# Gathering the column-tile matmuls of both attention stages of an early-fusion transformer kernel

## The chip, the cores and the metric

The kernel runs on 1 core of one Trainium2 chip, in a single launch. The metric is device time in microseconds (us). The median of 3 runs of the kernel before is 2841.33 us (2840.21 to 2851.71).

## What is computed

Sixteen elements of 165 tokens (a class token, 36 image patches, 128 text tokens) with 256 features go through four layers in float32. Each layer is `h = h + attn(layernorm(h))`, then `h = h + ffn(layernorm(h))`. The change touches the mixing part of layer 1 and of layer 3, two attentions with 16 heads of width 16. Cut to what matters:

```python
# layer 1: rotary embedding on q and k, no mask
q, k, v = ((x @ w.T).reshape(b, s, 16, 16) for w in (w_q, w_k, w_v))
att = softmax(einsum('bqhd,bkhd->bhqk', rope(q), rope(k)) / 4)
y = einsum('bhqk,bkhd->bqhd', att, v).reshape(b, s, 256) @ w_o.T
# layer 3: keys and values from a latent, causal, one rotary term for all heads
c_kv = x @ W_kv_down
k, v, q = c_kv @ W_k_up, c_kv @ W_v_up, x @ W_q
scores = (q.k per head + rope(x @ W_q_rope).rope(c_kv @ W_k_rope)) / sqrt(16 + 32)
y = softmax(causal(scores)) v, then @ W_o3
```

## The kernel before

Each attention is a block of its own in which every engine runs its own program, and semaphores order them. Both go through the 16 elements one after the other, software-pipelined over neighbouring elements. The 165 tokens are cut into QT = (83, 82). What the texts call a **visit** is a run of matmuls on TensorE (PE) that use 32 columns of the array each and write to 32 of the 128 PSUM partitions, so that up to four of them (heads `j`, at partitions `32*j`) lie side by side: a column tile.

**First attention** (`attention`, lines 1076 to 1456). An element `b` has NS = 8 steps `i`. In loop round `b`, step `i`, PE issues in this order: `scores` (L1204) of element b+1 at even `i`; `shifted` (L1234) of element b, the transposed scores with the maxima taken off; a projection (`q` at step 0, `k` at 2, `v0` at 4, `v1` at 6, L1154 and L1181) of element b+2; at steps 1 and 5 `turn_maxima` (L1188), a transpose of the maxima. The column-tile work stands at three places: `outputs(b, 0)` at step 7, `outputs(b-1, 1)` at step 1 (L1248, 16 matmuls each, 32 passes in the trace, since a float32 matmul is two) and `sums(b-1)` at step 3 (L1258, 32 matmuls, which add up the softmax's denominators). ScalarE (ACT) takes the exponential of each `shifted` block (L1348); `shifted` of the next step waits for it, since both use the one PSUM tile `pt`. VectorE (DVE) takes the maxima of each `scores` block (`largest`, L1416); `scores` waits for the `largest` before it, since there is one tile `ps`. DVE also rotates q and k (L1367 to L1375), subtracts the turned maxima (`subtract_maxima`, L1424, whose end also frees the tile `px` for the next projection), and at step 4 divides the outputs by the sums (`normalize`, L1432 to L1437). DVE runs these in program order. `outputs` of the next element waits for `normalize` (`o_ready`).

**Second attention** (`causal_attention`, L1485 to L1886, called for layer 3). An element has NS = 12 steps, 6 head groups of 3, 3 and 2 heads for each half of the queries (q = 0: steps 0 to 5, q = 1: steps 6 to 11). In step `i` of element `p`, PE issues `scores` (L1642), what stands in the table `AT` for this step (projections of element p+1, among them `qr` L1597 and `kr` L1593, the rotary parts, each as two products of 32 output features; and `o1`, `o0`, which spread the inverse sums, L1631), then `turn` of step i-2 (transposes of the probabilities, L1656), then `outputs` of step i-4 (the value products, L1674, one visit in every step). For q = 0 a head needs one matmul (2 passes), for q = 1 two (4 passes), and heads 3 and above wrap around to column tiles already used. ACT and DVE copy the transposes out to `pT`, which has 3 buffers; DVE adds the mask term (L1848), takes maxima (L1852), and evacuates projections; it fetches the next element's input `xs` (L1795) at the start of a period, behind all its work of the period before. `ckv` (L1589), the first projection, waits for that fetch.

## Time and profile before

| | |
|---|---|
| median of 3 runs | 2841.33 us |
| the profiled execution: its own time / its span | 2842.97 / 2841.2 us |
| PE / DVE / ACT / POOL busy over the span | 2513.1 (88%) / 1368.7 (48%) / 979.8 (34%) / 591.3 (21%) us |
| granted TensorE clock, mean over the span | 0.924 |
| first attention: first projection to last `normalize` | 970.8 to 1321.9 us |
| second attention: first projection to last normalization | 2188.3 to 2600.5 us |

The two attentions take some 760 us of the 2841. The rest (patch embedding, a mixer, a state-space scan, four mixtures of experts) isn't touched. A profile's row of PE names the line, the tiles, rows*columns of the array in use and how many passes are merged into one row. PE is pipelined: its next row may begin before the last one ends, so intervals between starts are what counts.

### The profile page before, as it was taken

Reading aid. Unit: us, or ns where it says so; the run is one execution under the profiler, and the core shown is the slowest. Engines: PE = TensorE matmul, PEld = TensorE weight load, DVE = VectorE, ACT = ScalarE, POOL = GpSimd, SP = SyncE. Lnnn points to the kernel's source line nnn. Section 1 sums busy time; section 2 is a strip of 40 time slices with the busy share of each in tenths; the row PEclk is TensorE's granted clock in tenths of the full one; section 3 lists DMA queues with packets and bytes.
Section 4 is the critical chain, followed back from the end, with each engine's and each line's share of the span. In section 5 each row is a group of like instructions: output and inputs, shape, how many; then the busy total and the mean of one; then the engine's idle time right before and its main releaser. Section 6 shows DMA issues by size and latency. Waiting matters only on the chain. (4 is left out here: it accounts for less than half of the span.)

```text
span 2841.2 us, 55853 instructions
## 1 busy us (share of the span) xinstructions
PE 2513.1 (88%) x17720; PEld 2000.0 (70%) x17721; DVE 1368.7 (48%) x3646; ACT 979.8 (34%) x3075; POOL 591.3 (21%) x578
## 2 busy tenths in 40 slices
PE   5899999789999499998799889699994999999597
PEld 3466767689999366666788557699993666666596
DVE  6566664511111477663566631311114888887411
ACT  2311211124334133331222334143342766665132
POOL 2000001223333132320000320133331222222132
PEclk9899999789999699996899869699997999999598
DMA  5000000443222200000100030333222000001552
GB/s 143 5 0 0 0 0 14 161 133 82 35 37 32 60 2 2 2 2 1 45 0 0 4 97 27 116 96 98 37 34 62 2 0 0 0 0 38 173 156 59
DMA packets 86042, 124.48 MB, mean 44 GB/s; under 512 B 15384, under 2 KB 70807, under 8 KB 85887
## 3 DMA queue, kind: packets, MB, share of 16 engines
q1 hardware_dynamic: 62654, 93.60, 10.8%
q0 software_dynamic: 22640, 29.17, 6.4%
q8 instruction: 64, 1.05, 0.2%
q10 hardware_dynamic: 640, 0.30, 0.1%
q14 instruction: 44, 0.35, 0.0%
HBM read 94.23 MB, written 33.60 MB: 45 GB/s over the span
## 5 line engine op out<-in xcount | busy, mean ns | idle before, releaser
L2428 ACT ACTIVATE ffn_hid<-ffn_ph,ffn_b 128x128 f32<-128x128 f32 x872 | 320.2, 367 | 493.1 <-PE ffn_ph L2408 433.4
L2408 PEld LDWEIGHTS ffn_ph<-ffn_xbT,moe_w 128*128 128x128 f32 x3488 | 411.9, 194 | 11.0 <-issue 5.5
L2408 PE MATMUL ffn_ph<-ffn_xbT,moe_w 128*128 128x128 f32 x3488 | 412.9, 277 | 4.3 <-DVE ffn_xbT L2441 2.7
L2415 PE MATMUL ffn_py<-moe_w,ffn_hid 128*128 128x256 f32 x1744 | 394.5, 379 | 0.0
L2415 PEld LDWEIGHTS ffn_py<-moe_w,ffn_hid 128*128 128x128 f32 x1744 | 322.9, 190 | 39.3
L2377 POOL DMA_INDIRECT hd_dram<-ffn_yb,ffn_put x109 | 173.2, 1589 | 338.5 <-DVE ffn_yb L2453 338.5
L2368 POOL DMA_INDIRECT ffn_xb<-xnd_dram,ffn_take x115 | 119.5, 1039 | 425.6 <-DVE ffn_take L2458 223.9
L1765 ACT ACTIVATE attn_pr<-attn_sc,attn_nb 82x165 f32<-82x165 f32 (+1 forms) x512 | 198.7, 389 | 21.1 <-PE attn_pt L1656 15.8
L2449 DVE TENSOR_TENSOR ffn_ya<-ffn_py,moe_b 128x256 f32<-128x256 f32 x109 | 46.3, 424 | 329.2 <-PE ffn_py L2415 329.2
L2441 DVE COPY ffn_xbT<-ffn_pt 128x256 f32<-128x256 f32 x112 | 47.5, 424 | 320.2 <-PE ffn_pt L2399 318.2
L1348 ACT ACTIVATE attn_pT<-attn_pt 82x660 f32<-82x660 f32 (+1 forms) x128 | 91.7, 717 | 188.5 <-PE attn_pt L1234 188.5
L1642 PE MATMUL attn_ps<-attn_km,attn_qT 128*82 128x495 f32 (+3 forms) x384 | 151.4, 476 | 1.7 <-issue 1.7
L1416 DVE TENSOR_REDUCE attn_mz<-attn_ps 83x8 f32<-83x1320 f32 x64 | 97.9, 1530 | 81.4 <-PE attn_ps L1204 78.9
L2520 PE MATMUL ffn_ph<-xT,moe_up 128*128 (+1 forms) x528 | 123.8, 371 | 13.1 <-DVEq L2547 13.1
L868 PE MATMUL mix_pf<-mix_v,mixer_fm 82*110 82x384 f32 (+3 forms) x384 | 129.4, 485 | 0.8 <-DVE mix_m L944 0.8
L2530 PE MATMUL ffn_py<-moe_down,ffn_hid 128*120 128x256 f32 x528 | 129.2, 379 | 0.7 <-DVE h L2562 0.7
L2520 PEld LDWEIGHTS ffn_ph<-xT,moe_up 128*128 128x128 f32 x528 | 101.7, 193 | 23.2 <-issue 13.2
L1234 PE MATMUL attn_pt<-attn_qp,attn_kp 32*82 32x165 f32 (+1 forms) x1024 | 104.2, 323 | 7.7 <-ACT attn_pT L1348 7.7
L1848 DVE TENSOR_TENSOR attn_sc<-attn_ps,attn_rm 83x249 f32<-83x249 f32 (+1 forms) x192 | 95.2, 496 | 32.4 <-PE attn_ps L1642 25.9
L2543 ACT ACTIVATE ffn_hr<-ffn_ph 128x240 f32<-128x240 f32 x132 | 48.8, 370 | 175.5 <-PE ffn_ph L2520 158.5
L726 POOL TENSOR_TENSOR h<-h,mixer_bias 120x256 f32<-120x256 f32 x22 | 15.6, 721 | 445.7 <-issue 445.7
L557 PE MATMUL ln_tp<-ident,ln_xn 120*128 120x120 f32 x176 | 39.6, 356 | 77.7 <-DVE ln_xn L547 75.6
(315 smaller groups left out, 4329.2 us busy)
## 6 DMA issues: line engine op xcount, KB each, us to landing
moe_w<-in_W_dram SPq DMA_DIRECT2D x48, 1024.0 KB, 7.8
hd_dram<-h SPq DMA_DIRECT2D x6, 720.0 KB, 4.8
xnd_dram<-layer_xn SPq DMA_DIRECT2D x6, 720.0 KB, 6.7
hd_dram<-h SPq DMA_DIRECT2D x6, 600.0 KB, 4.2
xnd_dram<-layer_xn SPq DMA_DIRECT2D x6, 600.0 KB, 4.1
moe_b<-in_b_dram SPq DMA_DIRECT2D x24, 128.0 KB, 8.8
h<-hd_dram SPq DMA_DIRECT2D x4, 720.0 KB, 7.2
out_dram<-hd_dram SPq DMA_DIRECT2D x1, 2640.0 KB, 10.7
```

Of the source, the lines that this page charges most:

```text
L868: last = nc.tensor.matmul(pf[j + c * pair][0:rows, 0:HC], fm[0:m, q, j * FA:j * FA + rows], v[0:m, s, q, c * HC:(c + 1) * HC], start=(q == ...
L1234: last = nc.tensor.matmul(pt[0:w, j, a * W:(a + 1) * W], kp[rows, b % 3, t, a, k0:k0 + w], qp[rows, b % 3, t, a, f:N], start=not causal, s ...
L1416: nc.vector.tensor_reduce(mz[0:m, b % 2, q, t, :].rearrange("p (j c) -> p j c", c=32)[:, :, 0:32:16], src, AX.X, ALU.max).then_inc(mx_done, 1)
L1642: nc.tensor.matmul(ps[i % 3][0:m, 0:n * SEEN[q]], qT[s][:, k, t0:t0 + m], km[s][:, k, h0:h0 + n, 0:SEEN[q]], start=True, stop=True).then_i ...
L1765: last = nc.scalar.activation(pr[0:m, i % 2, h, 0:W], src, ACT.Exp, bias=nb[0:m, q, hh:hh + 1], scale=scale, accum_out=sm[0:m, q, hh:hh + 1])
L2368: pool.indirect_dma_start(xb[:, :], None, core.xnd, bass.IndirectOffsetOnAxis(ap=take[:, 0:1], axis=0), bounds_check=T - 1, oob_is_err=Fal ...
L2377: pool.indirect_dma_start(core.hd, bass.IndirectOffsetOnAxis(ap=put[:, 0:1], axis=0), yb[:, :], None, bounds_check=T + SB - 1, compute_op= ...
L2408: last = nc.tensor.matmul(ph[m % 4][:, 0:SB], w1[s][:, k, m * P:(m + 1) * P], xbT[:, k, :], start=(k == 0), stop=(k == KD - 1))
L2415: last = nc.tensor.matmul(py[:, 0:D], hid[:, m, :], w2[s][:, m, :], start=(m == 0), stop=(m == KF - 1))
L2428: nc.scalar.activation(hid[:, m, :], ph[m % 4][:, 0:SB], func, bias=b1[:, ds((WS * i + s) * KF + m, 1)]).then_inc(h_ready, 1)
L2520: last = nc.tensor.matmul(ph[m % 4][:, 0:PAIR], up[:, k, m * P:(m + 1) * P], xT[:, k, ds(g * PAIR, PAIR)], start=(k == 0), stop=(k == KD - 1))
L2530: last = nc.tensor.matmul(py[(2 * e + j) % 3][0:TT, 0:D], hid[s][:, m, j * TT:(j + 1) * TT], down[:, m, :], start=(m == ms[0]), stop=(m == ...
```

## The change

In the first attention `outputs(b-1, 0)`, `outputs(b-1, 1)` and `sums(b-1)` stand one behind the other at step 1, ahead of `turn_maxima`, and `normalize` moves from step 4 to step 5, behind `subtract_maxima`. In the second, `outputs` handles two steps at once, in odd steps only (steps i-5 and i-4), `pT` has 4 buffers instead of 3, and within a pair the matmuls of the two steps are mixed in three of four cases. Beside that, the two 32-feature products of `kr` and of `qr` become one with 64 features: their second half is then read by DVE from partitions 32 to 63, and the table `sin` is held there.

```diff
+                        if i == 1 and exists(b - 1):
+                            outputs(b - 1, 0)
+                            outputs(b - 1, 1)
+                            sums(b - 1)
                         if i in TURNS and exists(b + 1 - TURNS[i]):
                             turn_maxima(b + 1 - TURNS[i], TURNS[i])
-                        if i == 7 and exists(b):
-                            outputs(b, 0)
-                        if i == 1 and exists(b - 1):
-                            outputs(b - 1, 1)
-                        if i == 3 and exists(b - 1):
-                            sums(b - 1)
...
-                        if i == 4 and exists(b - 1):
+                        if i == 5 and exists(b - 1):
                             normalize(b - 1)
...
-            self.sin = self.buffer("sin", [DR, N], a["sin3"])
+            self.sin = self.buffer("sin", [2 * DR, N], (lambda b: b[DR:2 * DR, :], a["sin3"]))
...
-        pT = r.sb("pT", [Q0, 3, 3, 2, 84])
+        pT = r.sb("pT", [Q0, 4, 3, 2, 84])
...
-                        for e in range(2):
-                            last = nc.tensor.matmul(bank[0:DR, e * N:(e + 1) * N], wkr[:, 0, e, :], ckv[:, :], start=True, stop=True)
+                        last = nc.tensor.matmul(bank[0:2 * DR, 0:N], wkr[:, 0, :, :].rearrange("p e d -> p (e d)"), ckv[:, :], start=True, stop=True)
...
-                        for e in range(2):
-                            for k in range(KD):
-                                last = nc.tensor.matmul(bank[0:DR, e * N:(e + 1) * N], wqr[:, k, e, :], xs[s][:, k, :],
-                                                        start=(k == 0), stop=(k == KD - 1))
+                        for k in range(KD):
+                            last = nc.tensor.matmul(bank[0:2 * DR, 0:N], wqr[:, k, :, :].rearrange("p e d -> p (e d)"), xs[s][:, k, :],
+                                                    start=(k == 0), stop=(k == KD - 1))
...
                     if q == 0:
-                        pe.wait_ge(early_read, NG * b + i + 1)
+                        pe.wait_ge(early_read, NG * b + i + 2)
                     else:
-                        pe.wait_ge(t_read, NG * b + i - NG + 3)
-                    for kt in KTS[q]:
+                        pe.wait_ge(t_read, NG * b + i - NG + 4)
+                    both = [(kt, u) for kt in KTS[q] for u in (i, i + 1)] if g % 3 == 0 or g == 4 else [(kt, u) for u in (i, i + 1) for kt in KTS[q]]
+                    for kt, u in both:
...
-                                                    v[s][0:w, kt, k * PAIRS + j, x, :], pT[0:w, i % 3, h, kt, 0:m],
+                                                    v[s][0:w, kt, k * PAIRS + j, x, :], pT[0:w, u % 4, h, kt, 0:m],
...
-                        late(p, before, s, i, outputs, 4)
+                        if i % 2:
+                            late(p, before, s, i, outputs, 5)
...
-                    nc.vector.tensor_tensor(rr[:, 1, :], bank[0:rows_, N:2 * N], sin[:, :], ALU.mult).then_inc(pj_read, 1)
+                    nc.vector.tensor_tensor(rr[:, 1, :], bank[rows_:2 * rows_, 0:N], sin[rows_:2 * rows_, :], ALU.mult).then_inc(pj_read, 1)
```

Lines below L1276 move up by 2 to 4 in the changed kernel. On PE, in the first attention, steps 0 to 4 of one element stand in this order before (`shifted` of L1234 of step 1 is the row behind the q projection, `pick` are the sums):

```order
L1154 MATMUL attn_px<-xT,attn1r_wq 128x165 x4
L1234 MATMUL attn_pt<-attn_qp,attn_kp 83x165 x4
L1188 MATMUL attn_px<-ident,attn_mz 128x83
L1188 MATMUL attn_px<-ident,attn_mz 128x82
L1248 MATMUL attn_po<-attn_pT,attn_v 32x165 x16
L1204 MATMUL attn_ps<-attn_km,attn_qc 82x330 x4
L1234 MATMUL attn_pt<-attn_qp,attn_kp 82x165 x4
L1154 MATMUL attn_px<-xT,attn1r_wk 128x165 x4
L1234 MATMUL attn_pt<-attn_qp,attn_kp 82x165 x4
L1258 MATMUL attn_po<-attn_pT,attn1r_pick 32x165 x32
L1204 MATMUL attn_ps<-attn_km,attn_qc 83x330 x4
L1234 MATMUL attn_pt<-attn_qp,attn_kp 83x165 x4
```

and so in the changed kernel, from the same q projection on:

```order
L1154 MATMUL attn_px<-xT,attn1r_wq 128x165 x4
L1234 MATMUL attn_pt<-attn_qp,attn_kp 83x165 x4
L1248 MATMUL attn_po<-attn_pT,attn_v 32x165 x32
L1258 MATMUL attn_po<-attn_pT,attn1r_pick 32x165 x32
L1188 MATMUL attn_px<-ident,attn_mz 128x83
L1188 MATMUL attn_px<-ident,attn_mz 128x82
L1204 MATMUL attn_ps<-attn_km,attn_qc 82x330 x4
L1234 MATMUL attn_pt<-attn_qp,attn_kp 82x165 x4
L1154 MATMUL attn_px<-xT,attn1r_wk 128x165 x4
L1234 MATMUL attn_pt<-attn_qp,attn_kp 82x165 x4
L1204 MATMUL attn_ps<-attn_km,attn_qc 83x330 x4
L1234 MATMUL attn_pt<-attn_qp,attn_kp 83x165 x4
```

The three visits are one block now, ahead of the turn; nothing stands between `shifted` of step 3 and the `scores` of step 4 any longer.

On DVE, in the first attention, from the `largest` of step 4 to that of step 6 (`mz` is `largest`, `rc` to `oT` are `normalize`, `qp` is `subtract_maxima`), before:

```order
L1416 TENSOR_REDUCE attn_mz<-attn_ps 83x8
L1432 RECIPROCAL attn_rc<-attn_po 128x165
L1434 STREAM_SHUFFLE attn_bc<-attn_rc 128x165
L1435 STREAM_SHUFFLE attn_bc<-attn_rc 128x165
L1437 TENSOR_TENSOR attn1r_oT<-attn_po,attn_bc 128x2x165
L1424 SCALAR_TENSOR_TENSOR attn_qp<-attn_px,attn1r_mrow,attn_qp 128x165 x2
L1416 TENSOR_REDUCE attn_mz<-attn_ps 82x8
```

and in the changed kernel:

```order
L1414 TENSOR_REDUCE attn_mz<-attn_ps 83x8
L1422 SCALAR_TENSOR_TENSOR attn_qp<-attn_px,attn1r_mrow,attn_qp 128x165 x2
L1430 RECIPROCAL attn_rc<-attn_po 128x165
L1432 STREAM_SHUFFLE attn_bc<-attn_rc 128x165
L1433 STREAM_SHUFFLE attn_bc<-attn_rc 128x165
L1435 TENSOR_TENSOR attn1r_oT<-attn_po,attn_bc 128x2x165
L1414 TENSOR_REDUCE attn_mz<-attn_ps 82x8
```

The four rows of `normalize` moved behind the subtraction and now stand directly ahead of the `largest` of step 6.

On PE, in the second attention (steps 3 to 6 of the last element, where fewer projections stand between), before:

```order
L1642 MATMUL attn_ps<-attn_km,attn_qT 83x249
L1656 MATMUL attn_pt<-ident,attn_pr 83x83 x2
L1674 MATMUL attn_po<-attn_pT,attn_v 32x83 x3
L1642 MATMUL attn_ps<-attn_km,attn_qT 83x166
L1656 MATMUL attn_pt<-ident,attn_pr 83x83 x3
L1674 MATMUL attn_po<-attn_pT,attn_v 32x83 x3
L1642 MATMUL attn_ps<-attn_km,attn_qT 82x495
L1656 MATMUL attn_pt<-ident,attn_pr 83x83 x3
L1674 MATMUL attn_po<-attn_pT,attn_v 32x83 x2
```

and in the changed kernel:

```order
L1638 MATMUL attn_ps<-attn_km,attn_qT 83x249
L1652 MATMUL attn_pt<-ident,attn_pr 83x83 x2
L1638 MATMUL attn_ps<-attn_km,attn_qT 83x166
L1652 MATMUL attn_pt<-ident,attn_pr 83x83 x3
L1672 MATMUL attn_po<-attn_pT,attn_v 32x83 x6
L1638 MATMUL attn_ps<-attn_km,attn_qT 82x495
L1652 MATMUL attn_pt<-ident,attn_pr 83x83 x3
```

Two visits of 3 value products each became one of 6, behind every other turn.

## Rows read from the trace of the kernel before

**Rows 1.** Windows: stretch, us; busy us of each engine; PEclk is granted clock
```profile
1100.00:1119.60 19.60, 18.35 (x254) 12.85 (x252) 13.59 (x24) 6.62 (x12) 5.62 (x6) 1.00 0.01 2
1270.00:1280.00 10.00, 8.11 (x146) 5.86 (x146) 4.00 (x5) 3.08 (x5) 0.00 (x0) 1.00 0.01 2
1285.00:1290.00 5.00, 4.89 (x48) 2.95 (x48) 0.45 (x1) 0.77 (x2) 0.00 (x0) 0.50 0.01 3
2195.00:2205.00 10.00, 8.26 (x38) 5.05 (x36) 6.26 (x17) 3.58 (x14) 4.46 (x2) 0.83 0.00 1
2396.60:2421.80 25.20, 23.75 (x212) 15.49 (x212) 20.89 (x63) 17.39 (x82) 5.98 (x4) 1.00 0.00 0
2414.60:2424.20 9.60, 9.24 (x86) 5.72 (x86) 9.17 (x26) 6.49 (x32) 0.62 (x1) 1.00 0.00 0
```

**Rows 2.** Timeline of PE, one steady element of the first attention: start, us, row
```profile
1110.48 1.34 PE L1248 MATMUL attn_po<-attn_pT,attn_v 83*32 83x165 f32 x32
1111.76 0.80 PE L1204 MATMUL attn_ps<-attn_km,attn_qc 32*83 32x330 f32 x8
...
1114.35 0.79 PE L1234 MATMUL attn_pt<-attn_qp,attn_kp 32*83 32x165 f32 x8
...
1117.09 0.80 PE L1204 MATMUL attn_ps<-attn_km,attn_qc 32*82 32x330 f32 x8
...
1119.68 0.79 PE L1234 MATMUL attn_pt<-attn_qp,attn_kp 32*82 32x165 f32 x8
1120.41 2.47 PE L1258 MATMUL attn_po<-attn_pT,attn1r_pick 83*32 83x165 f32 x64
1122.81 0.80 PE L1204 MATMUL attn_ps<-attn_km,attn_qc 32*83 32x330 f32 x8
1123.43 0.73 PE L1234 MATMUL attn_pt<-attn_qp,attn_kp 32*83 32x165 f32 x8
...
1125.11 0.79 PE L1234 MATMUL attn_pt<-attn_qp,attn_kp 32*83 32x165 f32 x8
1125.85 0.35 PE L1188 MATMUL attn_px<-ident,attn_mz 83*128 83x83 f32 x2
...
1126.75 0.77 PE L1234 MATMUL attn_pt<-attn_qp,attn_kp 32*82 32x165 f32 x8
1128.36 1.09 PE L1181 MATMUL attn_px<-attn1r_wv,xT 128*82 128x256 f32 x4 [0.84 <-DVEq L1428]
...
1130.10 1.34 PE L1248 MATMUL attn_po<-attn_pT,attn_v 83*32 83x165 f32 x32
```

**Rows 3.** Timeline of DVE in the same stretch: normalize, subtraction, maxima
```profile
1105.57 1.18 DVE L1432 RECIPROCAL attn_rc<-attn_po 128x165 f32<-128x165 f32 x1
...
1107.94 0.69 DVE L1424 SCALAR_TENSOR_TENSOR attn_qp<-attn_px,attn1r_mrow,attn_qp 128x165 f32<-128x165 f32 x2
1108.77 1.53 DVE L1416 TENSOR_REDUCE attn_mz<-attn_ps 82x8 f32<-82x1320 f32 x1
```

**Rows 4.** Timeline of PE, steady elements of the second attention
```profile
2384.35 0.34 PE L1674 MATMUL attn_po<-attn_pT,attn_v 83*32 83x83 f32 x6
2384.62 0.52 PE L1642 MATMUL attn_ps<-attn_km,attn_qT 128*83 128x166 f32 x2
...
2396.60 0.49 PE L1674 MATMUL attn_po<-attn_pT,attn_v 83*32 83x82 f32 x12 [0.49 <-DVE attn3r_oT L1835]
2397.02 0.79 PE L1642 MATMUL attn_ps<-attn_km,attn_qT 128*82 128x330 f32 x2
...
2400.24 0.82 PE L1589 MATMUL attn_pj<-attn_xs,attn3r_wkvd 128*128 128x165 f32 x4 [1.01 <-DVE attn_xs L1795]
...
2402.42 1.31 PE L1597 MATMUL attn_pj<-attn_xs,attn3r_wqr 128*32 128x165 f32 x8
2403.66 0.52 PE L1656 MATMUL attn_pt<-ident,attn_pr 82*83 82x82 f32 x4
```

**Rows 5.** Timeline of PE near the first attention's end: a visit of 32 passes
```profile
1286.14 2.43 PE L1248 MATMUL attn_po<-attn_pT,attn_v 83*32 83x165 f32 x32
```

More of the change, by code:

```diff
@@ L1662, in outputs @@
                     t0, m = QT[q]
-                    k, h0, n = GROUPS[g]
                     if g == 0:
@@ L1666, in outputs @@
                     if q == 0:
-                        pe.wait_ge(early_read, NG * b + i + 1)
+                        pe.wait_ge(early_read, NG * b + i + 2)
                     else:
-                        pe.wait_ge(t_read, NG * b + i - NG + 3)
-                    for kt in KTS[q]:
+                        pe.wait_ge(t_read, NG * b + i - NG + 4)
+                    both = [(kt, u) for kt in KTS[q] for u in (i, i + 1)] if g % 3 == 0 or g == 4 else [(kt, u) for u in (i, i + 1) for kt in KTS[q]]
+                    for kt, u in both:
                         w = QT[kt][1]
+                        k, h0, n = GROUPS[STEPS[u][1]]
                         for h in range(n):
@@ L1674, in outputs @@
                             last = nc.tensor.matmul(po[32 * j:32 * j + 32, k * N + t0:k * N + t0 + m],
-                                                    v[s][0:w, kt, k * PAIRS + j, x, :], pT[0:w, i % 3, h, kt, 0:m],
+                                                    v[s][0:w, kt, k * PAIRS + j, x, :], pT[0:w, u % 4, h, kt, 0:m],
                                                     start=(x == 0 and kt == 0), stop=(x == 1 and kt == KTS[q][-1]))
-                    if g == NG - 1:
+                    if g == NG - 2:
                         last.then_inc(o_done, 1)
@@ L1705, in _ @@
                 each_period(pe, period)
-                outputs(B - 1, 1, NS - 4)
                 for i in (NS - 2, NS - 1):
                     turn(B - 1, 1, i)
-                    outputs(B - 1, 1, i - 1)
-                outputs(B - 1, 1, NS - 1)
+                    outputs(B - 1, 1, NS - 4 if i == NS - 2 else NS - 2)
                 spread_inverses(B, B - 1, "o1")
@@ L1750, in turned @@
                     src = pt[i % 2][0:Q0, 0:n * 168].rearrange("p (h k m) -> p h k m", h=n, k=2)
-                    nc.scalar.activation(pT[0:Q0, i % 3, 0:n, 0, 0:Q0], src[:, :, 0, 0:Q0], ACT.Copy).then_inc(early_read, 1)
+                    nc.scalar.activation(pT[0:Q0, i % 4, 0:n, 0, 0:Q0], src[:, :, 0, 0:Q0], ACT.Copy).then_inc(early_read, 1)
                 def sequence(b):
@@ L1862, in turned @@
                         src = pt[i % 2][0:w, 0:n * 168].rearrange("p (h k m) -> p h k m", h=n, k=2)
-                        last = nc.vector.tensor_copy(pT[0:w, i % 3, 0:n, kt, 0:m], src[:, :, kt, 0:m])
+                        last = nc.vector.tensor_copy(pT[0:w, i % 4, 0:n, kt, 0:m], src[:, :, kt, 0:m])
                     last.then_inc(t_read, 1)
```

## Prediction

> **What bounds the kernel now.** I looked first at which engine fills the two stretches that the change touches, then at PE's timeline in one steady element of each, then at DVE's. In the first attention an element takes 1130.10 - 1110.48 = 19.62 us, of which PE is busy 18.35 and DVE 13.59 [rows 1, 2]: PE is the bound, with one wait of 0.84 us in it for DVE's subtraction [rows 2]. In the second an element takes 25.2 us, PE is busy 23.75, DVE 20.89, ACT 17.39 [rows 1]. That looks like PE too, but the load isn't even: in the 9.6 us from 2414.6, which are mostly steps 7 to 11, DVE is busy 9.17 [rows 1], and the first projection of the next element waits 1.01 us for DVE's fetch, which stands behind all of that [rows 4]. So PE time saved in the last five steps of an element mostly turns into waiting; saved in the first seven it counts.
>
> **What a visit costs.** In the first attention 64 passes of column-tile work take 1122.81 - 1120.41 = 2.40 us from start to the next block's start and 32 passes take 1.28 [rows 2]. So 32 passes are 1.12, and 0.16 is a fixed price of leaving. Entering costs 0.73 from the `shifted` ahead (1119.68 to 1120.41), the 0.74 that a step to a turn also takes (1125.11 to 1125.85) [rows 2]. In the second attention a visit of 6 passes takes 0.27, one of 12 takes 0.42 [rows 4]: the added 0.15 is two more passes on the same column tile, the fixed part 0.12. Its entering price has no row of its own; it lies between 0 and the 0.16 of leaving, and I take 0.15 for entering plus the slower first weight load of the `scores` behind it. The Trainium skill (TensorEngine Tiling (Array Packing), Key Properties) says that changing the tiling mode drains TensorE. If each change cost a full tail of a pass, about 0.2 us by the busy times that overlap in rows 2, the second attention's sum below would be some 0.5 us larger per element; the rows show less.
>
> **First attention.** PE's path from `scores` of step 0 to the turn of step 5 takes 1125.85 - 1111.76 = 14.09 us now [rows 2]. Three things change in it.
> - From `shifted` 1 to `scores` of step 2 it was 1117.09 - 1114.35 = 2.74. It becomes 0.73, the merged visit of 0.16 + 4 x 1.12 = 4.64, and the turn, 0.3: 5.67, so +2.93. Whatever waiting lay ahead of the turn is covered by the visit.
> - From `shifted` 3 to `shifted` 4 it was 1123.43 - 1119.68 = 3.75. Without the sums the pair is held apart only by the exponential between them, as steps 5 and 6 are: 1126.75 - 1125.11 = 1.64 [rows 2]. So -2.11.
> - The new path is 14.09 + 2.93 - 2.11 = 14.91.
>
> From the turn of step 5 on, PE alone would need 0.90 to `shifted` 6 (1126.75 - 1125.85), 0.7, the v projection's 1.02 without its wait of 0.84, and 0.65 from `shifted` 7 to the next `scores`, together 3.3: a period of 18.2 us and 1.4 gained, 22 us over the stage. But the next `scores` waits for the `largest` of step 6, since there is one `ps`, and that now stands behind the moved `normalize`. DVE's chain from the same turn: the turn 0.35, subtraction 0.69 and 0.14 to the next row, `normalize` 1107.94 - 1105.57 = 2.37, `largest` 1.53 [rows 2, 3], two handovers of about 0.06: 5.2 us. The period becomes 14.91 + 5.2 = 20.1 us, with PE idle 1.9 us ahead of every `scores` of step 0. That is +0.5 an element, 15 periods +7.5. At the end, where PE waits for exponentials (8.11 busy of 10 us [rows 1]), the separate visits filled such waits and now don't: estimated +2. Together +9.5. DVE's load isn't the cause, 13.59 of 19.6 us; its order is.
>
> **Second attention.** `qr` falls from 8 passes to 4 and `kr` from 4 to 2. Eight take 2403.66 - 2402.42 = 1.24 us [rows 4], 0.14 a pass without the ends, so 6 passes save 0.85. Of the visits, three pairs with q = 0 cost 0.42 instead of 2 x 0.27, saving 0.12 each, and three with q = 1 cost 0.70 instead of 0.84, 0.14 each; all six also save 0.15 of entering, 1.7 together. PE loses 2.5 us of work an element. What reaches the period is what lies in steps 0 to 6: the 0.85, two q = 1 pairs (0.58) and one and a half q = 0 pairs (0.40), 1.8. Against it, outputs of the even step come one step later and the inverse sums, made by DVE and spread by POOL, don't come sooner, so that `o1` starts to wait; I lay 0.6 on it. I take 1.2 of 25.2, over 16 elements -19. Ends: 2.5 (-40) if DVE follows PE, 0.5 (-8) if its chain holds the whole period. The rotation's read from partitions 32 to 63, the `sin` table and the fourth buffer cost nothing: same sizes and counts on DVE.
>
> **The clock.** In the steady elements the granted clock is 1.00 [rows 1]. At the first attention's end, after a stretch with 8.11 of 10 us busy, it is 0.50, 1.2 instead of 2.4 GHz, and a visit's busy time goes from 1.34 to 2.43 [rows 1, 2, 5]. There PE has no projections left, only `shifted`, `scores` and visits, and waits nearly a fifth of the time. The changed kernel has such a stretch in every element: `shifted` 7, 1.9 us idle, `scores`, `shifted` 0, less busy than the one that preceded the fall. The mean of 0.83 in a stretch of 10 us at the second attention's start [rows 1] is 3.4 us at the lower level, after PE had waited; so a dip can be short, and costs half its length where PE is the bound. I expect it in part of the elements: 3 to 6 dips of 3.4 to 10 us, 1.7 to 5 each, +14 as an estimate. In the second attention the wait at the fetch grows to 1.6 us and a dip or so may come too, +2. The skill (TensorE: Matmul & The Clock Gate, A second HAM failure mode) tells of a kernel whose clock oscillates because TensorE idles briefly between groups of matmuls; the rows at the first attention's end agree.
>
> **Sum.** +9.5 - 19 + 14 + 2 = +6.5 on the profiled execution's 2842.97 (span 2841.2), 2849.5; that execution lies 1.6 above the median, so 2848.
>
> **Rivals.**
> - *The clock holds.* Idle of 1.9 us per element is too little to lower it. For it: a wait of 0.84 in every element today, and 6% idle, at 1.00 [rows 1, 2]. Against: the fall at 81% busy. Then +9.5 - 19 = -9.5: 2832.
> - *The clock falls and stays* (slower). At 0.50 an element of the first attention is bound by PE twice over, and the column-tile block, now 4.6 us in one piece, doesn't bring it back: from 1285 to 1290 PE is busy 4.89 of 5 us, with a visit in it, and the clock stays at 0.50 [rows 1, 5]. It decides from about 45 us spent at half clock on: half of that, 22, with the 9.5 outweighs the 19 by over 0.5%. With 100 us at half clock: +50 + 9.5 - 19 = +40, 2880.
> - *DVE isn't in the way.* If `normalize` overlaps with what PE does, because the 5.2 us chain is shorter than its rows or the turn comes sooner, the first attention gains up to 22: -22 - 19 = -41; with a third of the gain, 2815. Against it: DVE takes its rows in program order.
> - *The gathering does nothing*, as the price of a visit lies in its passes: then only `kr` and `qr` are left, and the DVE chain: +9.5 - 8, no change. I count it to the forecast.
>
> **Chances.** Forecast (2838 to 2860) 0.44, clock holds (2826 to 2838) 0.26, clock stays low (2860 to 2890) 0.14, DVE out of the way (2805 to 2826) 0.16. What a measurement of this kernel can tell is about 0.5%, 14 us. Faster by more than that (below 2827): 0.18. Slower (above 2855.5), a fourth of the forecast's share and all of the low clock's: 0.25. Within: 0.57. The range leaves out the outer parts of the last two: 2818 to 2874.
>
> **What would show it.** First attention: period near 20.1 us at full clock; PE's `scores` of step 0 waiting about 1.9 us for the `largest`; the wait for the subtraction gone; `largest` of step 6 directly behind `normalize`; a granted clock below 1.00 between 1000 and 1280 us. Second: period near 24.0, `ckv` waiting some 1.6 us, a pair at 0.42 and 0.70. It would be wrong if the `scores` of step 0 doesn't wait, if the clock row stays at 1.00, or if the second attention's period falls by over 2 us or not at all.

## The result, and the profile after

The changed kernel takes 2886.77 us, the median of 4 runs (2869.54 to 2892.43), against 2841.14 for the kernel before: a ratio of 1.014, 95% interval 1.0108 to 1.0173. It is slower, and lies above 2874, the end of the predicted range. Here and below a kernel's runs are compared only where they lie within 1.5% of its fastest, which leaves out three runs of one kernel. The profiled execution took 2892.43 us (span 2890.6), 49.5 more than that of before, at a mean granted clock of 0.902 instead of 0.924. The page's line of busy times hardly moved:

```profile
PE 2532.7 (88%) x17624; PEld 2030.1 (70%) x17625; DVE 1368.2 (47%) x3646; ACT 980.9 (34%) x3075; POOL 591.6 (20%) x578
```

PE is busy 19.6 us longer, although it has less to do; DVE and ACT as before. The two stages, measured from the first projection to the last `normalize` in each trace, with the time that PE's clock spent at its lower level (1.2 GHz) inside them. The period is the time from an element to the next; a dip is a stretch at the lower level:

| stage of the profiled execution | before | changed |
|---|---|---|
| first attention, us (of it at half clock) | 351.6 (54.4) | 408.5 (153.9) |
| its period where the clock is full | 19.61 | 20.35 |
| second attention, us (of it at half clock) | 412.5 (9.7) | 403.6 (41.8) |
| its period where the clock is full | 25.26 | 24.02 |

So the first attention lost 56.9 us, the second gained 8.9, and the rest of the kernel is 1.4 longer. Windows of the changed kernel's trace (stretch; busy time of PE, PEld, DVE, ACT, POOL; granted clock): the first attention's middle, one undisturbed element, one dip, the stage's end, an element of the second attention.

```profile
1000.00:1250.00 250.00, 226.91 (x2690) 160.97 (x2686) 148.40 (x259) 72.72 (x132) 64.03 (x68) 0.87 0.01 2
1169.00:1189.35 20.35, 18.11 (x254) 13.13 (x255) 13.69 (x25) 6.61 (x12) 5.62 (x6) 1.00 0.01 2
1124.70:1145.20 20.50, 20.50 (x186) 14.49 (x186) 5.71 (x9) 2.15 (x3) 2.21 (x2) 0.50 0.00 1
1315.80:1377.60 61.80, 51.00 (x530) 33.18 (x526) 13.48 (x27) 10.76 (x15) 0.00 (x0) 0.50 0.00 1
2396.00:2420.00 24.00, 21.20 (x206) 14.45 (x206) 20.70 (x63) 17.31 (x83) 5.97 (x4) 1.00 0.00 0
```

Against 1.00 in the steady elements of before [rows 1] the mean clock over 250 us is 0.87. In the undisturbed element PE is busy 18.11 of 20.35 us, less than the 18.35 of before in a longer element. On PE, from the turn of step 5 to that of step 1, it reads:

```profile
1171.42 0.35 PE L1188 MATMUL attn_px<-ident,attn_mz 83*128 83x83 f32 x2
...
1174.05 0.79 PE L1234 MATMUL attn_pt<-attn_qp,attn_kp 32*82 32x165 f32 x8
1176.72 0.80 PE L1204 MATMUL attn_ps<-attn_km,attn_qc 32*83 32x330 f32 x8 [1.88 <-DVE attn_mz L1414]
1177.32 0.76 PE L1234 MATMUL attn_pt<-attn_qp,attn_kp 32*83 32x165 f32 x8
...
1179.32 0.79 PE L1234 MATMUL attn_pt<-attn_qp,attn_kp 32*83 32x165 f32 x8
1180.04 2.47 PE L1248 MATMUL attn_po<-attn_pT,attn_v 83*32 83x165 f32 x64
1182.33 2.44 PE L1258 MATMUL attn_po<-attn_pT,attn1r_pick 83*32 83x165 f32 x64
1184.70 0.36 PE L1188 MATMUL attn_px<-ident,attn_mz 83*128 83x83 f32 x2
```

and on DVE, from the subtraction to the `largest` of step 6, on which the `scores` at 1176.72 wait:

```profile
1171.82 0.69 DVE L1422 SCALAR_TENSOR_TENSOR attn_qp<-attn_px,attn1r_mrow,attn_qp 128x165 f32<-128x165 f32 x2 [0.88 <-PE attn_px L1188]
1172.65 1.19 DVE L1430 RECIPROCAL attn_rc<-attn_po 128x165 f32<-128x165 f32 x1
...
1174.51 0.50 DVE L1435 TENSOR_TENSOR attn1r_oT<-attn_po,attn_bc 128x330 f32<-128x330 f32 x1
1175.05 1.53 DVE L1414 TENSOR_REDUCE attn_mz<-attn_ps 82x8 f32<-82x1320 f32 x1
```

These answer to [rows 2] and [rows 3]. The value products and sums stand together and take 1184.70 - 1180.04 = 4.66 us (predicted 4.64). `normalize` stands between the subtraction and the `largest`, and `scores` waits 1.88 us (predicted 1.9). Two elements earlier the same rows read:

```profile
1124.66 1.41 PE L1204 MATMUL attn_ps<-attn_km,attn_qc 32*83 32x330 f32 x8 [1.89 <-DVE attn_mz L1414]
...
1130.91 4.63 PE L1248 MATMUL attn_po<-attn_pT,attn_v 83*32 83x165 f32 x64
...
1142.76 2.55 PE L1154 MATMUL attn_px<-xT,attn1r_wk 128*128 128x165 f32 x8
...
1145.27 0.51 PE L1204 MATMUL attn_ps<-attn_km,attn_qc 32*83 32x330 f32 x2
```

The wait is the same, 1.89 us, but the `scores` behind it take 1.41 us instead of 0.80 and the value products 4.63 instead of 2.47: the clock fell as the wait ended, and it came back 20.5 us later, at the end of the k projection. Between 1000 and 1300 us there are eight such dips, which start at 1032.5, 1059.8, 1100.8, 1124.7, 1155.4, 1216.8, 1240.7 and 1271.5 and last 17.1, 3.4, 6.8, 20.5, 3.4, 6.8, 20.5 and 3.4 us, 81.9 in all. Each starts during one of these waits or within 1.9 us of its end. There are twelve such waits in that stretch, so four of them passed without a dip.

The second attention, PE, rows that answer to [rows 4]: a pair of visits with 24 passes, the first projections, `o1`, a pair with 12 passes.

```profile
2402.76 0.76 PE L1672 MATMUL attn_po<-attn_pT,attn_v 83*32 83x82 f32 x24
2403.46 0.65 PE L1638 MATMUL attn_ps<-attn_km,attn_qT 128*83 128x249 f32 x2
2405.83 0.82 PE L1587 MATMUL attn_pj<-attn_xs,attn3r_wkvd 128*128 128x165 f32 x4 [1.73 <-DVE attn_xs L1792]
...
2407.44 0.78 PE L1593 MATMUL attn_pj<-attn_xs,attn3r_wqr 128*64 128x165 f32 x4
2408.15 0.52 PE L1652 MATMUL attn_pt<-ident,attn_pr 82*83 82x82 f32 x4
...
2412.15 0.64 PE L1627 MATMUL attn_pj<-ident,attn_rx 82*128 82x82 f32 x4 [0.84 <-POOL attn_rx L1727]
...
2415.71 0.48 PE L1672 MATMUL attn_po<-attn_pT,attn_v 83*32 83x83 f32 x12
2416.12 1.06 PE L1638 MATMUL attn_ps<-attn_km,attn_qT 128*82 128x495 f32 x2
```

The pairs cost 0.70 and 0.41 us to the next start (predicted 0.70 and 0.42), `qr` costs 0.71 instead of 1.24. Two waits grew or are new: `ckv` 1.73 for the fetch, `o1` 0.84 for POOL.

### The profile page after: what moved, and what is told of

Read it like the earlier page. It is cut to its first block and busy times, and to the rows that moved or that the text cites. A ratio compares the mean times of both kernels' runs of the same rounds, so it can differ in the third digit from the quotient of the medians.

```text
span 2890.6 us, 55661 instructions
## 1 busy us (share of the span) xinstructions
PE 2532.7 (88%) x17624; PEld 2030.1 (70%) x17625; DVE 1368.2 (47%) x3646; ACT 980.9 (34%) x3075; POOL 591.6 (20%) x578
## 5 line engine op out<-in xcount | busy, mean ns | idle before, releaser
L1234 PE MATMUL attn_pt<-attn_qp,attn_kp 32*82 32x165 f32 (+1 forms) x1024 | 116.6, 350 | 14.4 <-ACT attn_pT L1346 14.4
L1234 PEld LDWEIGHTS attn_pt<-attn_qp,attn_kp 32*82 32x82 f32 (+1 forms) x1024 | 80.2, 169 | 60.1 <-issue 28.2
```

Source lines behind the costliest of these rows:

```text
L1234: last = nc.tensor.matmul(pt[0:w, j, a * W:(a + 1) * W], kp[rows, b % 3, t, a, k0:k0 + w], qp[rows, b % 3, t, a, f:N], start=not causal, s ...
```

## The experiments

All ratios are to the kernel before, run beside it on the same chip. The theory was that the pause of 1.9 us ahead of the `scores` of step 0 lowers the clock. The first rival was that the long block of column-tile work does it, the second that PE's busy share over the whole element does.

**Either half alone.** First the changed first attention with the second attention of before.

> The changed first attention with the second as before. If the loss lies wholly in the first attention and each stage stands for itself: first attention 408 us as in the changed kernel (351.6 before), second 412.5, total about 2841 + 57 = 2898, with a granted clock below 1.00 in several stretches between 985 and 1320 us. If the two stages' changes act on each other (the later stage's gain comes only with the earlier change): the total would be near the changed kernel's 2887.

Measured: 2890.82 us (2886.27 to 2893.22), ratio 1.0166 (1.0129 to 1.0203). The first attention took 399.5 us with 137.2 at half clock (408 expected), the second 412.0. Four elements passed at 20.35 us before the first dip, at 1112.5; then the dips were 6.8, 20.5 and 3.4 us long, and the same three again 116 us later, as in the changed kernel from 1100.8 on. Then the second attention alone.

> The changed second attention with the first as before. Period 24.0 us at full clock instead of 25.26, so up to 16 x 1.24 = 20 us less; of this the dips of the granted clock that the changed kernel's trace shows in this stage take 5 to 10 back. Total 2821 to 2833. Rival (the stage is held by VectorE, not by TensorE's clock): the gain is the same 9 us as in the changed kernel, without any dip: 2832.

Measured: 2832.0 us (2821.02 to 2844.27), ratio 0.9952 (0.9927 to 0.9978). Second attention 396.4 us with 21.0 at half clock, period 24.0; first 348.9. The product of the two ratios is 1.0117, inside the interval of both together: the halves add up, and the whole loss lies in the first.

**Take the wait away, keep the gathered block.** The changed kernel, with `normalize` where DVE has time:

```diff
-                        if i == 5 and exists(b - 1):
+                        if i == 7 and exists(b - 1):
                             normalize(b - 1)
```

> The changed kernel with normalize of the first attention at step 7, behind the largest of step 6, so that the scores of step 0 no longer wait for it. Theory (the clock falls because TensorE idles 1.9 us there): period 18.3 to 18.6 us, granted clock 1.00 in nearly all of 1000 to 1280 us, first attention about 335 us, total 2805 to 2818. Rival (the gathered block of 4.7 us on a column tile, or steps without a visit, lower the clock by themselves): the wait is gone but the dips stay, first attention 375 us or more, total 2850 or more.

Measured: 2827.52 us (2823.38 to 2834.6), ratio 0.994 (0.992 to 0.996). The window of 250 us and a piece of an element on PE:

```profile
1000.00:1250.00 250.00, 240.25 (x3322) 172.69 (x3318) 178.42 (x318) 87.85 (x159) 75.26 (x80) 1.00 0.01 2
```

```profile
1217.77 0.51 PE L1234 MATMUL attn_pt<-attn_qp,attn_kp 32*82 32x165 f32 x4
1218.06 0.51 PE L1204 MATMUL attn_ps<-attn_km,attn_qc 32*83 32x330 f32 x2
1218.12 0.45 PE L1234 MATMUL attn_pt<-attn_qp,attn_kp 32*82 32x165 f32 x4
1218.37 0.75 PE L1204 MATMUL attn_ps<-attn_km,attn_qc 32*83 32x330 f32 x6
1219.47 0.80 PE L1234 MATMUL attn_pt<-attn_qp,attn_kp 32*83 32x165 f32 x8 [0.35 <-ACT attn_pT L1346]
```

The wait for the `largest` is gone, the clock holds at 1.00, and there is no dip from 1000 to 1259 us although the block of 128 passes stands in every element. That refutes the first rival: the block alone doesn't do it. The period is 18.83 us, 0.78 less than before, not quite the 18.3 to 18.6 expected: two waits of 0.35 us for ACT are left, of which the last row shows one. At the stage's end, from 1259.7 on, the clock is still low, so the stage took 350.8 us, only 0.8 less than before, where about 335 was expected; the kernel's 2827.52 lies above the expected 2805 to 2818 for the same reason.

**Make the wait without gathering anything.** The kernel before, with nothing changed but the place of `normalize`:

```diff
-                        if i == 4 and exists(b - 1):
+                        if i == 7 and exists(b - 1):
                             normalize(b - 1)
```

> The kernel before with only normalize of the first attention moved to step 7; nothing is gathered. outputs(b, 0) of step 7 then waits about 1.7 us for it in every element. Theory (an idle TensorE of nearly 2 us an element lowers the clock, whatever the order of the column-tile work): period 20.4 at full clock and dips of the granted clock in the steady elements, first attention 365 to 380 us, total 2855 to 2870. Rival (it takes the gathered block): no dip before 1280 us, 15 x 0.8 = 12 us more, total 2853 at most.

Measured: 2962.68, 2950.66, 2860.14 and 2949.98 us. The run at 2860.14 is the only one to compare. It lies 11.7 us above the 2848.47 of the kernel before, which is what the rival gives for the waits by their length alone (15 x 0.8 = 12), though it also lies in the theory's 2855 to 2870. Its mean granted clock is 0.922, inside the 0.919 to 0.927 of the runs of before. In that run, then, the wait cost nothing through the clock, as far as the totals tell; it has no trace. The other three have 0.883 to 0.889, and the trace is that of 2962.68. In it PE waits ahead of `outputs` of step 7, since `normalize` frees their bank; a row of it, and the stretch of the longest dip:

```profile
1057.45 2.20 PE L1248 MATMUL attn_po<-attn_pT,attn_v 83*32 83x165 f32 x32 [1.75 <-DVE attn1r_oT L1437]
```

```profile
1081.60:1283.00 201.40, 201.40 (x1498) 127.99 (x1488) 79.87 (x139) 38.52 (x69) 33.72 (x36) 0.50 0.00 1
```

In this execution six dips in the steady elements start at a wait of 1.64 to 1.75 us, with all visits where they were. The longest lasts 201.4 us, with PE busy all the time, and the first attention takes 469.1 us, 311.2 of it at half clock. What sends an execution of this kernel one way or the other isn't known. So the run doesn't settle whether the wait without the gathered block makes the loss of the changed kernel. That the clock can fall in the order of before is shown further down, by the kernel with the pairs alone.

**Keep the wait, give PE something to do in it.** The changed kernel, with five matmuls ahead of the waiting `scores` whose result nobody reads:

```diff
+                def filler(n):
+                    for _ in range(n):
+                        nc.tensor.matmul(px[:, 336:336 + N], wq[:, 0, 0:P], x_of(0, 0), start=True, stop=True)
...
+                        if i == 0 and not causal and exists(b - 1) and exists(b + 2):
+                            pe.wait_ge(px_read, taken["q", b + 2])
+                            filler(5)
```

> The changed kernel, normalize still at step 5, so the `scores` of step 0 still wait 1.9 us for VectorE. In that wait TensorE now does five matmuls (10 passes, about 1.4 us) whose result nobody reads, into the unused end of the projections' bank. They add work to an already too long element and take away nothing that was waited for. Theory (the idle time of 1.9 us in each element is what makes the clock fall): the dips of the steady elements go, the period stays at 20.3 to 20.5 us, the first attention takes 352 to 366 us instead of 408.5 with at most 80 us at half clock (its end, where there are no projections, still falls), and the kernel comes to 0.990 to 1.003 of the kernel before. Rival (the dips come from the gathered block of column-tile work, or from the shape of the order, and the idle time has nothing to do with them): the dips stay where they are, six or more in the steady elements, and the kernel stays at 1.012 to 1.020 of the kernel before or a little above for the added work.

Measured: 2851.66 us (2849.69 to 2855.6), ratio 1.0016 (0.9991 to 1.0041).

```profile
1173.37 1.67 PE L1265 MATMUL attn_px<-xT,attn1r_wq 128*128 128x165 f32 x10
1175.31 0.80 PE L1204 MATMUL attn_ps<-attn_km,attn_qc 32*83 32x330 f32 x8 [0.28 <-DVE attn_mz L1421]
```

```profile
1000.00:1250.00 250.00, 241.99 (x3196) 178.90 (x3197) 167.77 (x294) 81.61 (x148) 70.28 (x75) 1.00 0.01 2
```

Nothing that was late comes sooner: the `scores` still start when the `largest` is done, 0.28 us behind the filler, and the period is still 20.35. But the clock is 1.00, the twelve periods from 1028.8 us on lie between 20.34 and 20.38, and the kernel is level with before instead of 1.4% above. The first attention takes 371.9 us, a little above the 352 to 366 expected: its last three periods take 66.6 us, 60.2 of it at half clock. The filler is work on all 128 rows; whether work on 32 rows, like that of the `scores`, would do as well isn't shown.

**Keep the wait, add work elsewhere.** Filling the wait also raised PE's busy share. To tell the two apart, forty such matmuls ahead of the k projection, far from the wait, which bring the busy share of an element to that of before:

```diff
+                        if i == 2 and not causal and exists(b - 1) and exists(b + 2):
+                            pe.wait_ge(px_read, taken["k", b + 2])
+                            for _ in range(40):
+                                nc.tensor.matmul(px[:, 336:336 + N], wq[:, 0, 0:P], x_of(0, 0), start=True, stop=True)
```

> The changed kernel with added work of TensorE whose result nobody reads, as in the run that filled the wait, but away from the wait: 40 matmuls (80 passes, about 11.1 us) ahead of the k projection of step 2. The pause of 1.9 us ahead of the `scores` of step 0 stays as it is, while TensorE's busy share of an element rises from 0.89 (18.1 of 20.35 us) to about 0.93 (29.2 of 31.4), which is the share of the kernel before. Theory (the pause itself lowers the clock): at full clock the period is 31.3 to 31.6 us with a wait of 1.8 to 1.9 us in each, and there are still at least three dips between 1000 and 1400 us, with 30 us or more at half clock in the steady elements. Rival (it was the busy share of the whole element): no dip in the steady elements, every period 31.3 to 31.6. The time of the kernel is of no interest here: about 13 x 11.1 = 145 us above the changed kernel for the added work.

Measured: 3071.32 us, ratio 1.078 (1.0697 to 1.0863).

```profile
1239.18 1.41 PE L1204 MATMUL attn_ps<-attn_km,attn_qc 32*83 32x330 f32 x8 [1.88 <-DVE attn_mz L1418]
```

```profile
1225.00:1237.00 12.00, 11.65 (x99) 8.84 (x99) 5.97 (x14) 3.69 (x8) 3.42 (x4) 1.00 0.00 0
```

The wait is still 1.88 us, and the `scores` behind it take 1.41 us again, although PE is busy 11.65 of the 12 us that end just ahead of the wait, at a granted clock of 1.00. There are eleven dips between 1044 and 1475 us, eight of them 17.1 or 20.5 us long; one period, 31.57 us, passed at full clock. The rival of the busy share falls. The fall comes with the pause, however much PE has to do elsewhere in the element.

**A shorter pause.** The changed kernel with `normalize` at step 4 (`i == 5` becomes `i == 4` in the line above).

> The changed kernel with normalize of the first attention one step earlier (step 4 instead of 5), so that it stands ahead of the last subtraction on VectorE. By the timetable of VectorE the `scores` of step 0 are then no longer the ones that wait; the projection v1, whose bank the last subtraction frees, waits 1.2 to 1.3 us instead, period 19.8 to 20.0. Theory (a pause of TensorE of 1.9 us next to a thinly filled stretch lowers the clock, and a shorter one with dense work on both sides does not, or seldom): 0 to 4 dips in the steady elements, first attention 346 to 358 us, kernel 0.988 to 0.998 of the kernel before. Rival (any pause above one us does it): six or more dips, first attention above 380 us, kernel above 1.005.

Measured: 2839.68 us (2831.2 to 2845.59), ratio 0.996 (0.9939 to 0.998).

```profile
1166.83 1.09 PE L1181 MATMUL attn_px<-attn1r_wv,xT 128*82 128x256 f32 x4 [0.94 <-DVEq L1426]
```

```profile
1000.00:1250.00 250.00, 231.14 (x3132) 163.66 (x3125) 172.37 (x302) 84.76 (x155) 73.16 (x78) 1.00 0.01 2
```

PE waits 0.94 us at the v projection (1.2 to 1.3 expected) instead of 1.88 at `scores`, and the clock stays at 1.00, with no dip before the stage's end; period 19.84. The stage took 363.3 us, above the 346 to 358 expected, again through its last elements. This doesn't make a pause of that length safe, as the kernel with the pairs alone shows next; and since the pause moved too, its length and what stands beside it aren't told apart.

**The second attention in two pieces.** The kernel before with `kr` and `qr` merged and nothing else, and with the outputs paired and nothing else.

> The kernel before with one half of the second attention's change: the rotary projections kr and qr merged (6 passes of 128 rows instead of 12 of 32 columns each), outputs still step by step. The first attention is that of before: 350 to 353 us, period 19.6. Theory (the two halves add up on TensorE's path): period of the second attention 24.7 to 24.8 us instead of 25.26 at full clock, the stage 404 to 407 us instead of 412.5, kernel 0.996 to 0.999 of the kernel before. Rival (the gain of both together comes from the paired outputs alone and the rotary projections lie beside a wait): period 25.1 to 25.3, stage 411 to 413.

> The kernel before with the other half of the second attention's change: the outputs of two steps at a time, rotary projections as before. First attention 350 to 353 us. Theory (the halves add up): period of the second attention 24.4 to 24.5 us, the stage 399 to 403 us with at most 25 us at half clock, kernel 0.994 to 0.998 of the kernel before; with the run of the rotary projections alone the two savings (0.5 and 0.8 us) make up the 1.24 us of both together. Rival (the pairs only move work to where it is waited for, and the rotary merge carried it): period 25.0 to 25.3.

Measured: rotary merge alone 2834.72 us (2826.57 to 2854.15), ratio 0.9958 (0.9931 to 0.9985), period 24.83, stage 404.4; pairs alone 2838.9 us (2835.09 to 2850.46), ratio 0.9948 (0.993 to 0.9965), period 24.38, stage 409.5 with 34.1 at half clock, more than the 25 expected, much of it in dips of 3.4 us. The first attention is that of before in both. With the rotary merge alone it took 347.3 us. With the pairs alone it took 361.9 us where 350 to 353 was expected, for its clock fell in a steady element, at a pause of 0.85 us:

```profile
1067.98 1.98 PE L1181 MATMUL attn_px<-attn1r_wv,xT 128*82 128x256 f32 x4 [0.85 <-DVEq L1428]
```

```profile
1068.00:1078.20 10.20, 10.20 (x68) 6.67 (x68) 3.06 (x2) 1.87 (x4) 0.00 (x0) 0.50 0.00 0
```

The v projection takes 1.98 us instead of 1.09 and the period 24.44 instead of 19.61. The last kernel below, again with the order of before, has the same fall of 10.2 us at a pause of 0.85, from 1072.1 us on. The other three traces with that order (before, second half alone, rotary merge alone) have none. So a pause of 0.85 us in every element brought two falls in five traces of some thirteen such pauses each, where one of 1.88 us brought eight in twelve.

The periods of the second attention give -0.43 and -0.88 us an element, together -1.31, against -1.24 for both: they add up but for 0.07. That the merge saves PE 0.78 us and the period only 0.43 is told by PE's waits from 2280 to 2560 us in its trace (us in total, times, the longest):

```profile
PE attn_pj L1589 <- DVE attn_xs L1793: 11.1, 11, 1.0
PE attn_pj L1629 <- POOL attn_rx L1728: 5.0, 12, 0.5
PE attn_po L1672 <- DVE attn3r_oT L1833: 4.7, 11, 0.5
```

The row of `o1` in a steady element waits 0.47 us for POOL there; in the trace of before it has no such wait.

**The wait at the fetch, and the end of the first attention.** Three kernels, the first with `normalize` at step 7 and the copy of the next element's input made by GpSimd, ahead of its other work:

```diff
+                        fetch(2 * i + (s + 2), s)
                         widen(2 * i + s, 1)
...
-                    if exists(p + 1):
-                        fetch(p + 1, 1 - s)
```

> The changed kernel with normalize of the first attention at step 7, and in the second attention the copy of the next element's input (VectorE, 0.32 us, at the start of a period) is made by GpSimd some steps earlier. In the run with normalize at step 7 alone TensorE waits 1.7 us for that copy in every period of 24.0 us. Theory (the copy comes late, the way past it is free): the wait at the ckv projection goes, VectorE has 0.3 us less to do, period of the second attention 22.5 to 23.3 us, the stage 380 to 390 us, kernel 0.984 to 0.991 of the kernel before. Rival (VectorE, busy 0.86 of the time there, is late for the next thing instead): the 1.7 us come back at the scores or the turns, period 23.5 to 24.0, kernel 0.992 to 0.995.

Measured: 2810.58 us (2804.33 to 2812.32), ratio 0.9871 (0.9847 to 0.9896). The waits of PE in the same stretch of its second attention:

```profile
PE attn_pj L1627 <- POOL attn_rx L1727: 13.3, 12, 1.2
PE attn_pt L1652 <- ACT attn_pr L1769: 5.8, 13, 0.9
```

The 1.7 us for the fetch are gone. Some 0.7 of them come back: the wait for POOL's `widen` is 13.3 / 12 = 1.1 us instead of 0.8, and one of 5.8 / 13 = 0.45 for ACT is new. The period is 23.04 us on average instead of 24.0, the stage 381.1. In the second of these kernels filler also stands where the first attention has no projections left:

```diff
+                def filler(b, i):
+
+                    pe.wait_ge(px_read, free[b, i])
+                    for _ in range(3):
+                        nc.tensor.matmul(px[:, 336:336 + N], wq[:, 0, 0:P], x_of(0, 0), start=True, stop=True)
...
+                        if not causal and (b == B - 2 and i % 2 == 0 or b == B - 1 and i != 1):
+                            filler(b, i)
```

> The same, and in the last two elements of the first attention, where there are no projections left, TensorE does three matmuls (6 passes, 0.83 us at full clock) whose result nobody reads in each place where it would wait for ScalarE. Theory (there too the clock falls because of TensorE's pauses): the 65 to 75 us at half clock at the end of the first attention go for the most part, its last elements take 17 to 18 us instead of 20 to 25, the stage 333 to 342 us instead of 350.8, kernel 0.978 to 0.987 of the kernel before. Rival (the clock falls for another reason there, or the added work costs what it gives): stage 348 to 355 us, kernel as with the early copy alone.

Measured: 2789.41 us (2787.9 to 2792.1), ratio 0.9802 (0.9776 to 0.9828).

```profile
1250.00:1302.00 52.00, 48.02 (x686) 36.19 (x684) 22.49 (x43) 15.93 (x25) 3.43 (x4) 1.00 0.01 2
```

```profile
1288.37 0.79 PE L1235 MATMUL attn_pt<-attn_qp,attn_kp 32*83 32x165 f32 x8
1289.10 1.11 PE L1268 MATMUL attn_px<-xT,attn1r_wq 128*128 128x165 f32 x6
1290.13 0.79 PE L1235 MATMUL attn_pt<-attn_qp,attn_kp 32*83 32x165 f32 x8
```

Six passes stand between two `shifted` where PE had waited for ACT, and the next `shifted` starts 1.76 us behind the last, 0.12 later than without filler in [rows 2]. The clock is 1.00 to the end of the stage (0.50 before, [rows 1]), which takes 330.9 us with 13.8 at half clock, instead of 350.7 with 74.8. Thirty-three matmuls that compute nothing are worth 21 us. The third has the first attention's old order with the same fetch and filler:

> As the run before it, with the first attention's order of the kernel before (value products and sums spread over three steps, normalize at step 4). It tells what the gathering in the first attention is worth where no wait and no low clock covers it. From the undisturbed periods of 19.6 and 18.83 us theory expects 13 to 14 elements x 0.78 = 10 us more than with the gathered order: stage 343 to 352 us, kernel 0.982 to 0.991 of the kernel before. Rival (the gathered order gives back at its end or start what it gains in the steady elements): within 3 us of the run before it.

Measured: 2803.69 us (2797.13 to 2809.98), ratio 0.9841 (0.9814 to 0.9868), 14.3 us above the gathered order (10 expected). Its period is 19.61 against 18.83. In its profile one dip of 10.2 us in the steady elements makes a period 24.39, 4.8 more. So the gathering of the first attention is worth having, once no long pause stands in the element.

## Why the prediction was wrong

The predicted time was 2848 (2818 to 2874), the measured one 2886.77. The profiled executions differ by +49.5 where the sum had +6.5. By its own steps:

- **The wait that takes the place of the old one: right.** `scores` of step 0 waits 1.88 us (1.9 predicted), for DVE's chain, which took 1176.72 - 1171.42 = 5.30 from the turn (5.2). The rival in which DVE is out of the way didn't come; it came, and only then, when `normalize` was put elsewhere.
- **The period: small miss.** 20.35 instead of 20.1: PE's path to the turn is 15.05, not 14.91. Of that, 0.06 is the step from `shifted` 3 to `shifted` 4, taken as 1.64 from steps 5 and 6; it is 1.70 (see the last section). Over the twelve periods in question +8.9 us.
- **The end of the first attention: a miss.** It was put at +2. The last three periods take 66.3 us instead of 57.6, +8.6. Of these, 59.5 us are at half clock, 38.4 before. The block of 128 passes now stands in one piece in that stretch, where it takes 9 us, with DVE idle and ACT busy for 0.72 of them. The low clock carries most of the miss, not the block: from the last q projection to the stage's end it is 83.6 us here and 72.1 before, but 61.8 and 61.2 in the two kernels whose filler keeps the clock at 1.00 there. With the steady period 0.78 shorter in the first of these, that leaves some 1.4 us for the gathering, near the +2 of the sum.
- **The clock: the step that failed.** "I expect it in part of the elements: 3 to 6 dips of 3.4 to 10 us, 1.7 to 5 each, +14 as an estimate." The place, the cause and the price of a microsecond were right: without the pause, or with filler in it, the steady elements have no dip. The number and the length weren't, and so the term was too small by a factor of nearly three, 14 where 38.2 was measured: eight dips of 3.4 to 20.5 us, 81.9 us in all. The twelve periods exceed 12 x 20.35 by 38.2 us, 0.47 us for each us at half clock. The shortest length had been taken from a dip of 3.4 us at the second attention's start. The trace of before also had a long one, the fall at the first attention's end, which lasts 44.4 us, but that one was only used for the rival. Nothing in the rows said that a dip in between would end by 10 us.
- **The second attention.** The period is right: 24.02 against 24.0. PE had 2.5 us less work predicted; counted back from the period and the waits it is 1.24 + 0.72 (`ckv`) + 0.84 (`o1`) + 0.24 (`o0`, for DVE) - 0.49 (a wait of before that is gone [rows 4]) = 2.55. The 0.6 laid on `o1` is a wait of 0.84. But the stage had 32 us more at half clock than before in this execution, where +2 us was put for it, so it gave 8.9 instead of 17. Two dips among its steady elements, 13.7 and 6.8 us, start within 1.8 us of the end of a wait of 1.7 us for the fetch. In the run with this half alone it gave 16.1.
- **The chances.** The result falls where the rival "the clock falls and stays" was put, which had 0.14: 100 us at half clock, 2880. Measured are 99.5 us more at half clock in the first attention and 2887. That this fits is luck. The clock didn't stay low, it fell again and again; 21 of the 99.5 us lie at the stage's end; and the second attention gave 8.9 us, not 19. The rival's threshold is also a little off: 45 us at half clock make 22.5 + 9.5 - 19 = 13 us, 0.46%, not yet over 0.5%.

The sum as measured: 8.9 (period) + 8.6 (end) + 38.2 (dips) + 1.2 (rest of the stage) - 8.9 (second attention) + 1.4 (rest) = 49.4, and 49.5 without rounding. These are one execution of each kernel; the medians differ by 45.6 us.

## What to carry to other kernels

A pause of PE costs its length only while the clock holds. Here one of 1.9 us per element, worth 0.74 us of period, cost 38 us more through the clock, so a change that moves a wait is to be judged by the longest single pause that it makes and not by the busy share alone. A shorter pause is a smaller risk, not none: 0.85 us brought the clock down in two of five traces. Where such a pause can't be avoided, matmuls that compute nothing are cheap insurance: five of them in each wait, a row of 1.67 us, brought back 35 us, and 33 at a stage's end 21 us. And before gathering work on one engine, look at what the next engine in line has queued ahead of what will then be waited for: moving `normalize` by two steps turned the same change from +1.4% into -0.6%.

## What the runs showed that was not expected

- The fall comes at a pause, but how long the clock stays down differs by a factor of sixty: 3.4 to 20.5 us in the changed kernel, 201.4 in the execution of 2962.68 us of the kernel with the wait alone. In 31 dips of the steady elements of four traces (changed kernel 8, its first half alone 6, forty matmuls elsewhere 11, wait alone 6) the clock fell during the wait or within 1.9 us of its end, and so it did in the two dips behind pauses of 0.85 us. Why it came back at the end of the k projection after 20.5 us in one order and stayed away for six elements in the other, with PE busy 100% of the time in both, stays open, as does why some pauses pass without a fall; no run was made for it. The Trainium skill (TensorE: Matmul & The Clock Gate, A second HAM failure mode) tells of short idle times between groups of matmuls that make the clock go up and down; the traces agree, with pauses of 1.88 us and, seldom, of 0.85.
- Where `scores` and `shifted` stand side by side without other work between them, they run into each other. In the rows of the run with `normalize` at step 7 above, `scores` starts at 1218.06, before the last four passes of `shifted` at 1218.12. Each uses 32 rows of the array. The Trainium skill (TensorEngine Tiling (Array Packing), Key Properties) says that tiles work independently and load and multiply in parallel; these rows agree. The overlap doesn't delay `shifted`, which takes 1218.12 + 0.45 - 1217.77 = 0.80 us there as elsewhere. The next `shifted` comes 1.70 us later, where it is 1.64 between steps 5 and 6 [rows 2]. That goes with the change from 82 to 83 queries and not with the overlap: at the stage's end of the changed kernel, at half clock and with nothing between the blocks, the step from 82 to 83 takes 2.30 us and the one from 83 to 83 takes 2.20. Why it does isn't shown. The rows:

```profile
1338.38 1.40 PE L1234 MATMUL attn_pt<-attn_qp,attn_kp 32*82 32x165 f32 x8 [0.82 <-ACT attn_pT L1346]
1340.68 1.39 PE L1234 MATMUL attn_pt<-attn_qp,attn_kp 32*83 32x165 f32 x8 [0.91 <-ACT attn_pT L1346]
1342.88 1.40 PE L1234 MATMUL attn_pt<-attn_qp,attn_kp 32*83 32x165 f32 x8 [0.81 <-ACT attn_pT L1346]
```

- The price of column-tile work after other work is small. The pairs' 0.70 and 0.41 us to the next start came as predicted from 0.12 of fixed cost. The 0.15 for entering each visit has no row of its own; it is only in the total, 2.55 us of PE's work an element where 2.5 was predicted.
